# Activation tables of ScalarE loaded by hand around the reciprocal of a linear recurrence

### Which function is being tuned?

```python
rkv = einsum('blh,hu->blu', inputs, W_rkv) + b_rkv
r, k, v = split(rkv, 3, axis=-1)
r = sigmoid(r); k = exp(k); kv = k * v
u = concatenate([kv, k], axis=-1)
nu = exp(concatenate([nu_log, nu_log]))
gamma = exp(nu_log + gamma_log) - 1.0
lam = exp(-nu)
_, y = associative_scan(combine, (broadcast(lam), u), axis=1)   # y[t] = lam*y[t-1] + u[t]
u1, u2 = split(y, 2, axis=-1)
x = (u1 + gamma * kv) / (u2 + gamma * k + 1e-06) * r
return einsum('blu,uh->blh', x, W_o) + b_o
```

### Which lines change?

A table load written by hand drops every automatic one, so a load is written ahead of each stage. Tables with the silu are loaded at the start, those with the gelu ahead of each mixture of experts, those with the exponential and the tanh ahead of the recurrence. In each block of the recurrence one set that holds both the logarithm and the exponential is loaded ahead of the wait for the denominators, and the set of the gates behind the exponential.

```diff
         @block.scalar
         def _(act):
+            def tables(name):
+                act.preload_act_table_set(name)
+
+            tables("silu_and_others")
             loads = [
...
                 t0, t1, last = m * NT, (m + 1) * NT, (m + 1) * B - 1
+                tables("gelu_apprx_tanh_and_others")
                 tokens_high(t0)
...
+                tables("exp_and_others")
                 act.wait_ge(s("l_consts"), 1)
                 act.wait_ge(s("l_w"), 16 * 3)
                 act.sem_inc(s("l_xT"), 1)
...
                 def inverse(b):
+                    tables("natural_log_exp_and_others")
                     act.wait_ge(s("l_den"), b + 1)
                     if b >= 1:
                         act.wait_ge(s("l_xT"), b + 1)
...
                     act.activation(flat(l_inv), flat(l_inv), ACT.Exp, bias=l_const[:, 3:4], scale=-1.0).then_inc(s("l_inv"), 1)
+                    tables("exp_and_others")
```

### What does the profiler show before the change?

The page is one execution under the profiler, slowest core; times in us unless marked ns, Lnnn a source line. Parts: engine busy times, 40 slices in busy tenths (PEclk is TensorE's granted clock), DMA queues, the critical chain, the costliest instruction groups (busy, mean ns, idle before and its releaser), DMA issues.

```text
span 1388.4 us, 33048 instructions
## 1 busy us (share of the span) xinstructions
PE 992.2 (71%) x11963; PEld 727.7 (52%) x11963; DVE 1099.2 (79%) x3207; ACT 718.3 (52%) x1534; POOL 788.6 (57%) x670
## 2 busy tenths in 40 slices
PE   5547768678786555699999945655554599999960
PEld 2214455445555444588878832333333388878850
DVE  1487899989989885699788845898988689788845
ACT  3444354452534121567777736665664467777740
POOL 3332157666665516567777651267777747777650
PEclk9777769596876656699999976776676699999985
DMA  5101001111111102369788831112111659778839
GB/s 136 47 23 45 29 27 58 38 47 44 64 59 32 56 3 103 124 236 296 266 271 288 277 116 61 60 61 69 37 39 43 216 194 301 252 269 285 282 106 350
DMA packets 78624, 184.32 MB, mean 133 GB/s; under 512 B 16735, under 2 KB 44826, under 8 KB 68224
## 3 DMA queue, kind: packets, MB, share of 16 engines
q1 hardware_dynamic: 51280, 142.04, 30.7%
q0 software_dynamic: 17280, 35.70, 7.3%
q10 hardware_dynamic: 9904, 4.49, 1.2%
HBM read 131.20 MB, written 52.79 MB: 133 GB/s over the span
## 4 chain that ended last, share of the span: by engine, by line
PE 29%; DVE 27%; POOL 16%; issue 13%; ACT 7%; DMA 5%; SPq 1%; POOLq 0%; DVEq 0%; ACTq 0%
POOL xs L651 6%; POOL res L701 6%; PE ps L1605 5%; DMA res<-orow,idt 2%; POOL rn L634 2%; PE ps L1825 2%; PE ps L1827 2%; PE ps L1826 2%; PE ps L1837 2%; PE ps L1839 2%; PE ps L1838 2%; DVE prod L828 2%; DVE t_p L832 1%; PE ps L1643 1%; ACT ysc L1282 1%
## 5 line engine op out<-in xcount | busy, mean ns | idle before, releaser
L701 POOL DMA_INDIRECT res<-orow,idt x284 | 295.6, 1041 | 128.5 <-issue 79.8
L651 POOL DMA_INDIRECT xs<-ysc,slot_u x256 | 282.0, 1102 | 132.5 <-issue 72.8
L1140 DVE TENSOR_TENSOR hidl<-hidf,hidh 128x512 fp32r<-128x512 f32 (+1 forms) x320 | 198.5, 637 | 18.4 <-ACT hidh L1467 12.8
L1465 ACT ACTIVATE hidf<-ps,wb 128x512 f32<-128x512 f32 (+1 forms) x320 | 198.8, 656 | 4.7 <-PE ps L1827 3.9
L1825 PE MATMUL ps<-yTh,wb 128*128 128x512 f32 (+1 forms) x320 | 127.0, 397 | 0.0
L1837 PE MATMUL ps<-hidh,wb 128*128 128x512 f32 (+1 forms) x320 | 124.7, 390 | 0.0
L1826 PE MATMUL ps<-yTl,wb 128*128 128x512 f32 (+1 forms) x320 | 119.6, 374 | 0.0
L1827 PE MATMUL ps<-yTh,wb 128*128 128x512 f32 (+1 forms) x320 | 119.6, 374 | 0.0
L1839 PE MATMUL ps<-hidh,wb 128*128 128x512 f32 (+1 forms) x320 | 117.8, 368 | 0.0
L1838 PE MATMUL ps<-hidl,wb 128*128 128x512 f32 (+1 forms) x320 | 117.4, 367 | 0.0
L1475 ACT ACTIVATE out_t<-ps,wb 128x512 f32<-128x512 f32 (+1 forms) x80 | 51.4, 642 | 116.3 <-PE ps L1839 116.3
(11 more groups left out here) (265 smaller groups left out, 2550.5 us busy)
## 6 DMA issues: line engine op xcount, KB each, us to landing
wb<-wblob SPq DMA_DIRECT2D x80, 1032.0 KB, 6.3
xt<-xs SPq DMA_DIRECT2D x62, 288.0 KB
wblob<-hl SPq DMA_DIRECT2D x16, 512.0 KB
fin<-res SPq DMA_DIRECT2D x14, 512.0 KB, 10.6
hidf<-res SPq DMA_DIRECT2D x10, 512.0 KB, 4.1
res<-orow,idt POOLq DMA_INDIRECT x284
xs<-ysc,slot_u POOLq DMA_INDIRECT x256, 2.5
rs<-res SPq DMA_DIRECT2D x8, 512.0 KB, 4.5
```

Of the source, the lines that this page charges most:

```text
L651: pool.indirect_dma_start(xs[:, :], bass.IndirectOffsetOnAxis(slot_u[:, g % 2, k, n:n + 1], 0), ysc[:, g % 2, n, :], None).then_inc(s(f"mo ...
L701: pool.indirect_dma_start(res[m][:, :], bass.IndirectOffsetOnAxis(idt[:, t % IR, j:j + 1], 0), orow[:, t % OR, j, :], None, bounds_check=2 ...
L1140: ve.tensor_tensor(hidl[:, t % 2, c, 0:n], hidf[:, t % 2, c, 0:n], hidh[:, t % 2, c, 0:n].bitcast(F32), ALU.subtract)\
L1465: ins = act.activation(hidf[:, t % 2, c, 0:n], ps[:, c, 0:n], ACT.Gelu_apprx_tanh, bias=b_col)
```

### How long did it take before?

| | |
|---|---|
| time, median of 3 runs | 1388.56 us (1386.71 to 1389.43) |
| profiled execution, span | 1388.4 us |
| PE busy | 992.2 us (71%) |
| DVE busy | 1099.2 us (79%) |
| ACT busy | 718.3 us (52%) |
| POOL busy | 788.6 us (57%) |
| chain that ended last | PE 29%, DVE 27%, POOL 16%, issue 13%, ACT 7%, DMA 5% |

### What was predicted before the run?

No engine alone sets the recurrence's pace; a chain of waits through ScalarE, VectorE and GpSimd does. Four loads of 1.28 us leave it, 5.1 us less, nothing for the other moved loads: 1383.5 us, range 1379.5 to 1388.0 us.

### Faster or slower?

Change in run time: -0.35%.

The changed kernel takes 1380.82 us (median of 14 runs, 1377.73 to 1391.55), the kernel before 1386.24 us in the same runs. The ratio is 0.9965 with a 95% interval of 0.995 to 0.998, so the change brings 0.35%, about 4.9 us.

A forecast was written before the change was run, and what follows sets the result against it.

The forecast's parts named there:

- The sum: Recurrence: the chain of waits holds the load between logarithm and exponential four times, 4 x 1.28 = 5.1 us less, 1383.5 us.
- the four blocks: Recurrence: four of eight blocks have the moved load on the chain, 1.28 us each; others run through GpSimd or TensorE.
- The load ahead of the logarithm: Recurrence, ScalarE: this 1283 ns load stays on the path, since ScalarE reaches it late; no gain from it.
- What follows the exponential: Recurrence: routing copies and next gates keep their time behind two loads and two passes; only the reciprocal comes 1.28 us sooner.
- I count nothing: Start and ahead of the gelu: the moved loads should lie in time ScalarE waits anyway, so no gain is counted.
- VectorE's scans: Recurrence: scans 1.28 us earlier stretch GpSimd's scatters and square roots, about 1393 us; chance of over 0.2% slower 0.07.
- The milder one: Recurrence: GpSimd's scatters end just behind and take back half, about 1386 us; chance of a time within 0.2% 0.24.

### Why was the prediction right in its sum, and where its steps missed?

**The main cause.** The gain comes from the table load that stood between the logarithm and the exponential of the reciprocal; the change moves it behind the exponential. With the load put back there in every block and everything else as changed, the kernel took 1386.17 us (ratio 0.999, interval 0.9973 to 1.0006) and a repeat of that order 1385.55 us (0.9997, interval 0.9981 to 1.0012); the changed kernel has 0.9965 (0.995 to 0.998). So the order in the recurrence makes about 0.0028 of the time, an estimate of 3.9 us of the 4.9 us gained, which these intervals leave open by some 0.002 to either side. The stage of the recurrence took 255.8 to 256.3 us in three traces with the load between, and 250.6, 253.4 and 253.7 us in three with the load behind. The price of the place says the same from the other side: one load more between the two functions in each of 8 blocks cost 0.70%, about 9.8 us of the 10.3 us that the loads last.

**The sum: four blocks of eight in which the chain of waits holds the moved load, 4 x 1.28 = 5.1 us less, and 1383.5 us.** Right in size: 4.9 us were measured. The time of 1380.82 us is lower than the one named mainly because the sum started from three runs with a median of 1388.56 us, where 14 runs of the kernel before have 1386.24 us. VectorE's wait for the reciprocal fell by 5.0 us, from 11.5 to 6.5 us, five waits as before. That the size came so close is in part luck, as the four blocks below show.

**The load ahead of the logarithm was to stay on the path.** Right. ScalarE is idle 0.1 us ahead of the logarithm in both kernels. The Trainium skill, "ScalarE: Activation LUTs", section "What ACT_TABLE_LOAD costs", gives about 1283 ns for a load and about 1380 ns for a drain with every switch, 2.66 us together. The trace agrees on the load, 1283 ns, and shows no drain: before, the exponential began 2.47 us behind the logarithm, now it begins 1.19 us behind it, 1.28 us less, the load alone. The measurement decides.

**What follows the exponential, the routing copies above all, was to keep its time, as it still comes behind two loads and two passes.** Right, and it limits the gain: TensorE's wait for these copies did not fall (15.0 us before, 15.7 us after, 18.1 and 17.9 us in two more traces with the changed order in the recurrence). The prediction didn't say that they are on the path too. With the load that now stands behind the exponential moved behind those copies this wait fell to 11.4 us and the kernel took 1376.88 us (0.9942, interval 0.9921 to 0.9962). One load more behind the exponential cost 0.0038, about 5.3 us over 8 blocks, without touching VectorE's wait. So a load between the functions costs about 1.2 us a block and one behind them about 0.7 us; the difference over 8 blocks, 4.5 us, agrees with the gain, with some 4 us of uncertainty.

**The four blocks were to give a whole load each.** Wrong for at least two of them. In the trace of the change the steps from logarithm to logarithm lost a whole load in the first two blocks alone (26.16 to 24.83 us and 26.12 to 24.85 us). At the other two of the four, the fourth and the sixth logarithm, the steps stayed (29.10 and 28.97 us, 29.11 and 29.50 us). At the fourth the chain changed over to the load behind the exponential, the copies and TensorE; at the sixth GpSimd's scatters ended just behind VectorE's statistics and gave its square root 0.5 us instead of 1.28 us. In two other traces of the same recurrence the second block changed over as well, with TensorE's projections partly at the lower clock, and the first three steps gained 0.2 to 0.3 us instead of 2.6 us. The sum was made up in other places: in the trace of the change the last step gained 1.5 us and the way from the last logarithm to the second mixture 1.3 us. Why these gained is not shown.

**"I count nothing" for the loads at the start and ahead of the gelu.** Right for the start: before, the load ahead of the silu ended at 20.17 us and the silu waited for TensorE until 24.89 us. Wrong for the gelu: the load stood behind the second group of tokens, with ScalarE late, and moving it brought the first gelu 0.61 us sooner in each mixture (1.90 to 1.29 us behind those tokens). In the traces of the second mixture it did more: with the load late TensorE paused for 2.86 us and ran the next matmuls at a granted clock of 0.50, 0.63 us each; with it early it paused for 1.80 us and stayed at 1.00, 0.39 us each, and the step between the first two outputs fell from 11.9 to 9.1 us. With the load late but ten unused matmuls in the pause, the clock stayed at 1.00, the step was 9.1 us and the time 1381.01 us (0.9954), against 1383.32 us (0.998) without them. The second mixture took 292.9 and 294.3 us in the two traces with the late load and an unfilled pause, and 287.2 to 289.6 us in the eight others.

How much of the measured gain this is stays open. The timed runs show less than the traces: with the load put back between logarithm and exponential and the gelu's loads early, the kernel gained only 0.0003 to 0.001 over the kernel before, while the changed recurrence with the gelu's loads late lacks 0.0015 to the change. That is 0.4 to 2 us, all within the intervals.

**The rivals.** That VectorE's scans, now earlier, would stretch GpSimd's work until the kernel got slower did not happen: the scatters took 282.0 us before and 283.7 us after, the square roots 60.6 and 59.7 us. The milder one, that the scatters end just behind and take back part of the gain, did happen at the sixth logarithm, as told above.

### What carries over to other kernels?

Here a table load cost by what waited right behind it: eight between the functions 9.8 us, eight behind them 5.3 us. So put it behind the result that another engine waits for, and then look for who waits for the next result of the same engine, since that wait can become the path. If one set holds two functions that follow each other, no load has to stand in the middle of the dependence. The Trainium skill ("ScalarE: Activation LUTs", section "Table sets: the hidden batching unit") lists a set that holds both the exponential and the logarithm, so that the logarithm followed by the exponential takes one load. The trace agrees that both run from one load, 1.19 us apart from start to start; but the number of loads in the whole kernel hardly changed (21 to 20), so the place made the gain.

Where one engine's order lengthens a pause of TensorE, read the granted clock of the stretch behind the pause, not the pause alone. And take the path from more than one execution: the same recurrence took 250.6 us in one trace and 253.4 us in another, with another chain.

### What was not expected of the hardware?

A pause of TensorE that was longer by 1.1 us (2.86 against 1.80 us) came with a step longer by 2.8 us, because the matmuls behind it began at the 1.2 GHz level. In the recurrence a lower granted clock went along with another chain: with the same order there, one trace took 250.6 us and two others 253.4 and 253.7 us, and in these two the projections of the second block took 1061 and 1059 ns in the median, against 592 ns.

Two written loads of the same set in a row left one load in the trace (20 in all), two of different sets left both (28).
